# Ternary weight preparation moved between the two matmul stages of a fused two-layer kernel

**Profiler page.** The page is one execution under the profiler, slowest core; times in us unless marked ns, Lnnn a source line. Parts: engine busy times, 40 slices in busy tenths (PEclk is TensorE's granted clock), DMA queues, the critical chain, the costliest instruction groups (busy, mean ns, idle before and its releaser), DMA issues.

```text
span 4777.7 us, 69487 instructions; the slowest of 8 cores (4738.1 to 4777.7 us)
## 1 busy us (share of the span) xinstructions
PE 4201.1 (88%) x25856; PEld 1984.1 (42%) x25856; DVE 2326.0 (49%) x3228; ACT 2132.2 (45%) x2683; POOL 232.9 (5%) x425
## 2 busy tenths in 40 slices
PE   3888888699997888769998996999899799999999
PEld 2777676244443333334222222422222244444444
DVE  1666787022215334426343443734344376666675
ACT  2665443333222212202888894288789322222221
POOL 0011111100001001100000000000000000000000
PEclk9998799899998999889999998999999899999999
DMA  8445453843444324422001003200100311111111
GB/s 160 140 151 150 134 150 108 233 130 115 125 118 150 111 91 125 126 69 84 23 10 36 23 29 108 67 14 10 36 27 27 117 56 45 45 45 45 45 45 36
DMA packets 161555, 401.09 MB, mean 84 GB/s; under 512 B 20295, under 2 KB 36807, under 8 KB 160713
## 3 DMA queue, kind: packets, MB, share of 16 engines
q1 hardware_dynamic: 111994, 226.75, 14.7%
q0 software_dynamic: 49232, 169.90, 13.3%
HBM read 314.80 MB, written 109.05 MB: 89 GB/s over the span
## 4 chain that ended last, share of the span: by engine, by line
PE 74%; DMA 9%; DVE 6%; DVEq 4%; issue 3%; another core or an unknown queue 1%; ACT 1%; POOL 0%; ACTq 0%; SPq 0%; POOLq 0%
PE ps L1540 9%; PE ps L909 9%; PE ps L1570 9%; PE ps L1236 7%; PE ps L455 7%; PE ps L1223 7%; PE ps L1240 5%; DMA wnb<-L_ffn_W 3%; PE ps L867 3%; PE ps L1195 3%; PE ps L1299 3%; PE ps L1184 2%; PE ps L902 2%; PE ps L1266 2%; DMA s_w1t<-ternb 1%
## 5 line engine op out<-in xcount | busy, mean ns | idle before, releaser
L1327 ACT ACTIVATE Pr<-ps,shc 128x1024 bf16<-128x1024 f32 x1024 | 1109.5, 1117 | 160.8 <-PE ps L1223 112.2
L867 PE MATMUL ps<-xnB,w1f 128*128 128x512 bf16 x2048 | 499.5, 404 | 61.5 <-ACT hT L945 53.6
L945 ACT ACTIVATE hT<-ps,b1c 128x512 bf16<-128x512 f32 x256 | 173.2, 683 | 716.1 <-PE ps L867 715.7
L1236 PE MATMUL ps<-Pr,vk 128*64 128x512 bf16 x2048 | 419.1, 405 | 64.4 <-DVEq L1407 64.4
L1540 PE MATMUL ps<-u,q 128*128 128x512 fp8e4 x2048 | 466.3, 381 | 10.4 <-DVE z L1609 5.5
L1586 ACT ACTIVATE h<-z 128x512 bf16<-128x512 f32 x256 | 161.2, 630 | 701.7 <-DVE z L1609 701.6
L909 PE MATMUL ps<-w2f,hT 128*128 128x512 fp8e4 x2048 | 447.2, 379 | 0.0
L1570 PE MATMUL ps<-u,q 128*128 128x512 fp8e4 x2048 | 447.2, 379 | 0.0
L1223 PE MATMUL ps<-qT,kT 64*128 64x512 bf16 x2048 | 402.3, 388 | 11.5 <-ACT Pr L1327 2.5
L1240 PE MATMUL ps<-Pr,onesb 128*64 128x512 bf16 x2048 | 396.4, 382 | 0.0
L867 PEld LDWEIGHTS ps<-xnB,w1f 128*128 128x128 fp8e4 x2048 | 207.1, 103 | 324.7 <-issue 123.9
(11 more groups left out here) (175 smaller groups left out, 5377.6 us busy)
## 6 DMA issues: line engine op xcount, KB each, us to landing
wna<-L_ffn_W POOLq DMA_DIRECT2D x128, 512.0 KB, 4.1
wnb<-L_ffn_W POOLq DMA_DIRECT2D x128, 512.0 KB, 5.1
xt<-x_in SPq DMA_DIRECT2D x16, 1024.0 KB, 7.7
xr<-x_in SPq DMA_DIRECT2D x32, 512.0 KB, 4.4
s_x<-xr SPq DMA_DIRECT2D x32, 512.0 KB, 2.6
xk<-s_xn SPq DMA_DIRECT2D x16, 1024.0 KB, 5.5
xh<-s_x SPq DMA_DIRECT2D x64, 256.0 KB, 2.7
s_x<-xh SPq DMA_DIRECT2D x64, 256.0 KB, 2.0
```

The lines of the kernel that those rows point to most:

```text
L867: mm = t.matmul(o, K.w1f[:, ft * D + j * P:ft * D + (j + 1) * P], xb[:, :, j, :], start=j == 0, stop=j == 7)
L1236: t.matmul(bank(K, 4)[par * 64:par * 64 + 64, :], K.vk[:, hc:hc + 64], pr[:, par * 512:(par + 1) * 512], start=kt == 0, stop=kt == 15, ski ...
L1327: a.activation(K.Pr[i % NP][:], bank(K, 2 * (i % 2), 2), AF.Exp, bias=K.shc[:], scale=0.125).then_inc(S.a_ex, 1)
```

**Starting point.**

- times: 4763.83, 5026.84, 5134.32 us (median 5026.84)
- profiled execution: 4778.83 us, span 4777.7 us on its slowest core
- cores of that execution: 4738.1 to 4777.7 us
- TensorE matmuls busy: 4201.1 us (88%)
- VectorE busy: 2326.0 us (49%)
- ScalarE busy: 2132.2 us (45%)
- phase 2, first to last matmul of its two layers: 855 to 2098 us of the span

**Task.**

```python
def _L0_ffn_ref(x, W1, b1, W2, b2):
    h = jnp.einsum('bsd,fd->bsf', x, _ternary(W1)) + b1
    h = jax.nn.gelu(h, approximate=False)
    return jnp.einsum('bsf,df->bsd', h, _ternary(W2)) + b2

def bitlinear(x, W, b):          # both linears of L1_ffn
    w_scale = jnp.clip(jnp.mean(jnp.abs(W)), EPS, None)
    Wq = jnp.clip(jnp.round(W / w_scale), -1.0, 1.0) * w_scale
    x_scale = jnp.clip(jnp.max(jnp.abs(x), axis=-1, keepdims=True), EPS, None)
    xq = jnp.clip(jnp.round(x * (QB / x_scale)), -QB - 1.0, QB) * (x_scale / QB)
    return jnp.einsum('bnd,hd->bnh', xq, Wq) + b

xn = _layernorm(x)
x = x + _L0_attn_ref(xn, ...) + _L0_ffn_ref(xn, ...)
xn = _layernorm(x)
x = x + _L1_attn_ref(xn, ...) + _L1_ffn_ref(xn, ...)
```

**Change tried.** Phase 2's prep_abs calls go from between the gelus to behind them, so that ScalarE runs 16 of them after a block's last gelu. The prep_tern calls go from the first-layer loop of VectorE to its second-layer loop: 6, 6 and 4 tiles after token tiles 0, 1 and 2. The load buffers of phase 2 grow from two to five and the stage buffers from two to four (in phase 1 too, where the load buffers stay three). The transposes of qh and xn1 on TensorE come two weight tiles later, with the copies and stores that follow them.

```diff
-    K.tern = [... for i in (0, 1)]
+    K.tern = [... for i in range(4)]
...
-    ve.wait_ge(S.stg[m % 2], K.stg_base[m % 2] + 16 * (m // 2))
+    ve.wait_ge(S.stg[m % 4], K.stg_base[m % 4] + 16 * (m // 4))
...
-        prep_buffers(K, sk, "b", 2)
+        prep_buffers(K, sk, "b", 5)
...
 def p2_pe(K):
-            if n >= 1 and ft >= 6 and ft % 6 < 2 and ft < 26:
-                tl = 4 * (n - 1) + ft // 6 - 1
-                if ft % 6 == 0:
+            if n >= 1 and ft >= 8 and ft % 6 in (2, 3) and ft < 28:
+                tl = 4 * (n - 1) + (ft - 8) // 6
+                if ft % 6 == 2:
...
 def p2_se(K):
-                if ft % 6 == 1:
+                if ft % 6 == 4 and ft >= 10:
+                    tl = 4 * (n - 1) + (ft - 10) // 6
                     k = K.T1.take(("x1", tl))
...
-            if n < 4 and ft % 2 == 0:
-                prep_abs(K, 1, 16 * n + ft // 2)
+        if n < 4:
+            for i in range(16):
+                prep_abs(K, 1, 16 * n + i)
...
 def p2_ve(K):
-            if n >= 1 and ft >= 6 and ft % 6 == 0 and ft < 26:
-                tl = 4 * (n - 1) + ft // 6 - 1
+            if n >= 1 and ft >= 9 and ft % 6 == 3 and ft < 28:
+                tl = 4 * (n - 1) + (ft - 9) // 6
                 k = K.T0.take(("q", tl))
...
             if n == 4 and ft == 0:
                 prep_scale_ve(K, 1)
-                prep_tern(K, 1, 0)
-            m = p2_tern_at(n, ft)
-            if m is not None and m < 63:
-                prep_tern(K, 1, m + 1)
...
         for tt in range(4):
...
             v.bn_aggr(mv[:, tt, :], K.bn2[:, tt * 12:(tt + 1) * 12])
+            if n >= 4 and tt < 3:
+                for i in range(4 if tt == 2 else 6):
+                    prep_tern(K, 1, 16 * (n - 4) + 6 * tt + i)
...
 def p2_sp(K):
-            if n >= 1 and ft >= 7 and ft < 27 and ft % 6 in (1, 2):
-                tl = 4 * (n - 1) + ft // 6 - 1
-                if ft % 6 == 1:
+            if n >= 1 and ft >= 10 and ft < 30 and ft % 6 in (4, 5):
+                tl = 4 * (n - 1) + (ft - 10) // 6
+                if ft % 6 == 4:
```

More of the change, by code:

```diff
@@ L192, in emit_all @@
     S.t1, S.t1e = sem("t1_full"), sem("t1_free")
-    S.wl = [sem(f"wn_ld{i}") for i in range(3)]
-    S.stg = [sem(f"stage_st{i}") for i in range(2)]
+    S.wl = [sem(f"wn_ld{i}") for i in range(6)]
+    S.stg = [sem(f"stage_st{i}") for i in range(4)]
     S.p_abs = sem("prep_abs")
@@ L200, in emit_all @@
     K.wl_val = {}
-    K.wl_cnt = [0, 0, 0]
-    K.stg_base = [0, 0]
+    K.wl_cnt = [0] * 5
+    K.stg_base = [0] * 4
     with nc.allow_non_contiguous_dma(reason="one-time small bias loads"):
@@ L277, in prep_buffers @@
     K.below = [sk.enter_context(nc.sbuf_tensor(f"below{tag}{i}", [P, D], BF16)) for i in (0, 1)]
-    K.tern = [sk.enter_context(nc.sbuf_tensor(f"tern{tag}{i}", [P, D], F8)) for i in (0, 1)]
+    K.tern = [sk.enter_context(nc.sbuf_tensor(f"tern{tag}{i}", [P, D], F8)) for i in range(4)]
 def prep_load_wn(K, L, n):
@@ L335, in prep_tern @@
     v.drain()
-    ve.wait_ge(S.stg[m % 2], K.stg_base[m % 2] + 16 * (m // 2))
-    v.scalar_tensor_tensor(K.tern[m % 2][:], K.wn[s][:], K.th[:, c:c + 1], K.below[m % 2][:],
+    ve.wait_ge(S.stg[m % 4], K.stg_base[m % 4] + 16 * (m // 4))
+    v.scalar_tensor_tensor(K.tern[m % 4][:], K.wn[s][:], K.th[:, c:c + 1], K.below[m % 2][:],
                            ALU.is_gt, ALU.subtract, saturate=False).then_inc(S.p_tern, 1)
@@ L345, in prep_store @@
     dst = K.s_w1t[L].ap()[m] if m < 32 else K.s_w2t[L].ap()[m - 32]
-    K.nc.gpsimd.dma_start(dst, K.tern[m % 2][:]).then_inc(S.stg[m % 2], 16)
+    K.nc.gpsimd.dma_start(dst, K.tern[m % 4][:]).then_inc(S.stg[m % 4], 16)
 PREP1 = (0, 2, 4, 6, 8, 11, 12, 15)
@@ L417, in phase1 @@
         p1_sp(K)
-        K.stg_base = [512, 512]
+        K.stg_base = [256] * 4
 def p1_first(b, c):
@@ L567, in p1_gp @@
         prep_store(K, 0, m)
-    for i in (0, 1):
-        K.gp.wait_ge(S.stg[i], 512)
+    for i in range(4):
+        K.gp.wait_ge(S.stg[i], 256)
 def p1_se(K):
@@ L845, in phase2 @@
         p2_sp(K)
[L848 to L852, removed]
 def p2_pe(K):
@@ L931, in p2_gp @@
         prep_store(K, 1, m)
-    for i in (0, 1):
-        gp.wait_ge(S.stg[i], K.stg_base[i] + 16 * 32)
+    for i in range(4):
+        gp.wait_ge(S.stg[i], K.stg_base[i] + 16 * 16)
     gp.wait_ge(S.wT_cv, 16 * 32)
@@ L950, in p2_se @@
                              AF.Sqrt, bias=K.epsc[:]).then_inc(S.a_sd, 1)
-            if n >= 1 and ft >= 5 and ft < 26:
-                tl = 4 * (n - 1) + (ft + 1) // 6 - 1
-                if ft % 6 == 5:
+            if n >= 1 and ft >= 5 and ft < 29:
+                if ft % 6 == 5 and ft < 24:
+                    tl = 4 * (n - 1) + ft // 6
                     se.wait_ge(S.v_xc, tl + 1)
```

**Effect.** Faster: a run takes 4.0% less time than it did.

The changed kernel takes 4580.05 us at best (4580.29 us in the profiled execution), against 4763.83 us before; the ratio is 0.9598 (95% interval 0.9579 to 0.9616). The forecast of 4,590 us beside 4,764 us is a ratio of 0.9635. The medians over all four executions, 4697.43 us after (above the forecast's range of 4,565 to 4,640 us) and 4899.09 us before, hold slower executions at a lower granted clock (0.874 to 0.921 on the cores of the changed kernel, in place of 0.963 to 0.974), and all times compared here leave those out.

The account below looks back on a forecast made before the run. TensorE was taken to set the pace in phase 2, idle only in first-layer stages; cutting these from 691 to 504 us gains 187 us, less 7 us for block 0, giving 4,590 us against 4,764 us, range 4,565 to 4,640 us.

Parts of the forecast that it names:

- the sum: Phase 2: first-layer stages fall from 691 us to 504 us, a gain of 187 us, less 7 us for block 0.
- takes both kinds of work off that path: First-layer stages: moving sums and ternary tiles away ends TensorE's waits, 122.8 us for qh and 53.6 us for gelus.
- the condition under which the moved work would fit: Second layer: 16 ternary tiles, 32.5 us plus drains, fit in 60 us free; their loads need about 45 us.
- for the two stage buffers: First-layer stages: the ternary tiles themselves were said to wait 181.4 us for the two stage buffers.
- A first-layer stage was put at 63 us: Phase 2 afterwards: 61 us of matmuls and transposes plus 2 us for block start and square root.
- Block 0 was put at 70 us: First block of phase 2: 7 us taken off the gain, as the layer's own weights are still arriving.
- One term of the forecast: Second layer: some 5.8 MB of loads for 11 tiles a block, beside casts and stores, need about 45 us.
- The 122.8 us that the prediction gave for qh: First-layer stages: TensorE's wait for qh, which stands behind ternary tiles on VectorE.
- The other side: The strongest way to a slower kernel: transfers keep their old pace, time about 4,850 us; slower was given 0.02.
- The feared way: Second layer: tiles at 6.2 us outlast it by 45 us in four blocks, sums by 20 us in four.

**Why the sum came out nearly right and the reason was only half right.**

**The cause.** Most of the gain came from the deeper buffers, not from the moves. With five load and four stage buffers and nothing moved the kernel took 0.967 of its old time; with everything moved and the old two and two buffers it took 4775.0 us beside 4772.18 us, no gain; with both it took 0.9598. Five load buffers alone gave 0.9709, four stage buffers alone 0.9827, and putting the transposes back changed nothing (0.9585). With five load and four stage buffers, moving the ternary tiles but not the sums gave 0.9668, no more than moving nothing; the 0.7 per cent that were left came from the place of the sums, most of it in block 0 (26 of 34 us on core 1). What the deeper buffers removed was VectorE's wait for transfers ahead of the tiles, 181.4 us for stores before, and with it TensorE's waits for qh, which fell from 107.8 to 7.1 us inside the phase with nothing moved.

**The step that failed.** The prediction credited the moves ("takes both kinds of work off that path") and had the buffers only as the condition under which the moved work would fit. That is the step that failed. For the ternary tiles it was the other way round: their transfers had to be hidden, and once they were, the tiles fitted between the quantisations and their place hardly mattered (131.5 us a block there, 129.14 us moved). That 4,590 us came within 10 us of 4,580 us does not speak for the reason given: the sum only took the waits out of the first-layer stages, and it is the same whichever part of the change takes them out. In that respect the number was luck.

The stage buffers also grew in phase 1, but none of the gain came from there: tiles in phase 1 did not wait for stores in the kernel before either (core 7), and phase 2 began at 846.5 us before and 850.1 us after, as a mean of the eight cores.

**Why a tile waited.** The numbers were in the trace of before. VectorE idled 181.4 us ahead of 64 tiles until a store had landed, more than the 130 us that the tiles took. The timeline of before, core 7, shows one turn and the wait of TensorE behind it (columns: start, us, engine, line, what, and the idle time before it with what ended it):

```profile
1456.19 1.28 DVE L337 SCALAR_TENSOR_TENSOR ternb<-wnb,th,belowb 128x1024 fp8e4<-128x1024 f32 x1 [0.49 <-issue]
...
1463.58 1.28 DVE L337 SCALAR_TENSOR_TENSOR ternb<-wnb,th,belowb 128x1024 fp8e4<-128x1024 f32 x1 [4.84 <-DMA s_w1t<-ternb]
...
1465.42 0.53 POOL L291 DMA_DIRECT2D wnb<-L_ffn_W  x1 [6.02 <-DVE ternb L337]
1465.94 0.55 POOL L346 DMA_DIRECT2D s_w1t<-ternb  x1
...
1470.09 1.28 DVE L337 SCALAR_TENSOR_TENSOR ternb<-wnb,th,belowb 128x1024 fp8e4<-128x1024 f32 x1 [4.57 <-DMA s_w1t<-ternb]
...
1475.20 0.69 DVE L1000 TENSOR_SCALAR qh<-xr 128x1024 bf16<-128x1024 f32 x1
...
1476.04 1.01 PE L878 MATMUL ps<-ident,qh 128*128 128x128 bf16 x8 [8.12 <-DVE qh L1000]
```

In the kernel's program GpSimd issues load m+1 ahead of store m-2. With two load buffers that load waits until tile m-1 (1463.58) has freed its buffer. The store of tile m-2, which was finished at 1457.47, therefore goes out only at 1465.94, and its landing 4.15 us later, at 1470.09, starts tile m: 6.5 us a turn for 2.03 us of work. The trace names the store, but the load ring was the larger part of it. With five load buffers and the same two stage buffers 61 of the 64 stores went out 0.56 us or less behind their tile and 19.5 us of the wait were left (core 5); with four stage buffers and two load buffers 54.6 us of waiting for loads took its place (core 2). The prediction's reading, that the tiles wait "for the two stage buffers", was thus true of the trace and short of the cause. TensorE paid because the quantisation of qh stood behind these tiles in VectorE's order: here it waited 8.12 us.

The Trainium skill (Perfetto Trace Analysis, Optimization Strategy) says that the same gap repeating on an engine can mean too few buffers. The gap of 4.6 to 4.8 us ahead of these tiles agrees, although it stood on VectorE, which was about half busy, and not on the engine that should be saturated.

The Trainium skill (DMA: Bandwidth & Descriptors, Anatomy of one DMA, the GpSimd path) gives about 2.0 us and bytes over 436 GB/s for one transfer; for a tile of 128 KB that makes an estimate of 2.3 us. The store measured 4.15 us here, with a load of 512 KB issued 0.52 us ahead of it by the same engine, and the 64 stores of the kernel before had medians of 4.1 us (W1) and 3.9 us (W2), so the measured time is the one used above.

**The sizes.** The forecast took 180 us off the 1243 us that phase 2 filled on core 7, which leaves 1063 us. On core 1 the phase filled 1234.5 us before (840.6 to about 2075 us) and 1042.5 us after (860.0 to about 1902.5 us), a gain of 192 us. The mean span of the eight cores fell by the same 192 us (4753.5 to 4561.4 us); the lowest times, each that of a slowest core, are 184 us apart.

The 20.5 us between 1063 and 1042.5 us are accounted for as follows. A first-layer stage was put at 63 us and measured 60.07 us, because the 61 us of matmuls that it was built on came from a stage with waits in it, at a mean granted clock of 0.97. With the waits gone the same matmuls are 58.91 us at 1.00, and the wait for the first gelus beside the square root was 1.1 us, not 2. That is seven times 2.9 us. Block 0 was put at 70 us and measured 65.2 us. The reason given for its longer stage, that loads still arrive there, was right: with the sums back between the gelus it took 82.7 us. Block 4 gave 4 us back, with the scale of the new weights in it.

One term of the forecast does not come out of the figures beside it: 5.8 MB of loads at 236 GB/s are 24 us, not 45 us, and the share of the casts and stores was not stated. It decided nothing, as the second layer of block 4 moved 172 GB/s over its 69 us without growing.

**What held.** That TensorE sets the pace and idles only in the first-layer stages was right: its waits for qh and for gelus there fell from 107.8 and 53.6 us (core 7) to none and 8.9 us (core 1). The 122.8 us that the prediction gave for qh held 15.0 us of the tail behind the phase, which did not change. So was the view that VectorE and ScalarE have room under the second layer, which stayed at 69.07 us, and that loads keep up with five buffers: the sums waited 84.3 us for loads in all, and those of block 1 still ended by 1095 us, some 28 us before its second layer did (1123.6 us).

**The other side.** The feared way, tiles that keep a pace of 6.2 us and outlast the second layer by 45 us, is what the kernel does with the moves and two-deep rings: 6.3 us a tile, 47.6 to 51.4 us a block (176.70 to 180.57 less 129.14). Its time was put at 4,850 us and was 4775.0 us, as the sums, which the prediction charged with 20 us in each of four blocks, did not outlast anything even with two buffers (129.14 us a block in blocks 1 to 3).

**What to carry to other kernels.**

Before moving work to where an engine is free, see whether the work itself is long or only its wait: 2 us of work in a turn of 6.5 us asks for deeper rings first, and a moved wait comes along (4775.0 us with the moves alone). A wait that the trace puts down to a store may be held up by what the issuing engine has to wait for ahead of it in its own order; compare when the data was ready with when the transfer was issued. Work that is in nobody's way late in a phase can still be in the way in its first block, when the phase's own weights are on their way (82.7 against 65.2 us).

**What the runs showed that was not expected.**

- The two halves of the change wanted different things. The ternary tiles gained from the rings alone (131.5 us a block unmoved, 177 to 181 us moved without deeper rings). The sums' blocks 1 to 3 gained from the place alone (129.14 us a block with two load buffers) and nearly as much from five load buffers alone (130.19 and 131.87 us, against 137 to 141 us before). Only block 0 asked for the move: its first stage took 83.6 us with five load buffers alone (core 5) and 65.2 us in the changed kernel (core 1).
- The gain of the two rings is far from the sum of their parts: 2.9 per cent and 1.7 per cent alone, 3.3 per cent together. Either one opens the turn that held a tile; the second finds little left.
- Waits cost TensorE more than their length. The first layer's 2048 matmuls were busy for 499.5 us with the waits (mean 404 ns each, overlapping; core 7) and 459.3 us without (382 ns, core 1), so about 40 us of the gain were faster matmuls. The granted clock of a stage with the ternary tiles was 0.86, a mean between 1.2 and 2.4 GHz, where TensorE had stood idle for qh, and 1.00 in a stage of the changed kernel without such waits.
